# DLRM tower: three tables multiplied in plain fp32, small Pool pieces behind each gather with a wait, and a new order of late layers and relus

**Profiler page.** How to read it: one execution, slowest core, us unless ns; L and a number is a source line. 1 busy time by engine, 2 the same in 40 slices (tenths; PEclk the granted TensorE clock), 3 DMA queues, 4 the chain that set the end, 5 groups by cost and what they waited for, 6 DMA issues and landing times.

```text
span 90.0 us, 1548 instructions; the slowest of 8 cores (86.8 to 90.0 us)
## 1 busy us (share of the span) xinstructions
PE 62.2 (69%) x606; PEld 57.9 (64%) x606; DVE 45.6 (51%) x110; ACT 38.5 (43%) x85; POOL 45.0 (50%) x61
## 2 busy tenths in 40 slices
PE   0036089993780399669725996960999999499971
PEld 0023089982770399578615996951999999379960
DVE  1057999627930899969999000398000029900000
ACT  3109901584424042556280022399114429932231
POOL 0048799899989998999898986000000000000000
PEclk9999999999955558999997599997557999999999
DMA  1989999999999962111111212101000000000000
GB/s 21 188 209 297 292 311 341 326 320 314 322 324 308 303 234 64 31 33 29 55 33 29 58 29 66 29 0 16 14 4 0 0 7 0 12 11 0 7 0 0
DMA packets 2462, 10.43 MB, mean 116 GB/s; under 512 B 803, under 2 KB 1132, under 8 KB 1942
## 3 DMA queue, kind: packets, MB, share of 16 engines
q1 hardware_dynamic: 1374, 8.07, 29.8%
q0 software_dynamic: 1024, 2.10, 8.9%
q10 hardware_dynamic: 56, 0.15, 0.6%
HBM read 10.21 MB, written 0.00 MB: 114 GB/s over the span
## 4 chain that ended last, share of the span: by engine, by line
PE 38%; DVE 18%; POOL 15%; DMA 14%; issue 8%; ACT 3%; DVEq 0%
POOL emb L318 13%; DMA emb<-tbl,ids_ok 10%; DVE z L336 7%; PE hp L525 6%; PE hp L491 6%; DVE hot L441 6%; PE hp L493 5%; PE dots L512 5%; DMA ids_lim<-ids_cold 4%; PE dots L525 4%; DVE emb L328 3%; PE hp L535 2%; PE hp L523 2%; PE dots L523 2%; PE hp L528 1%
## 5 line engine op out<-in xcount | busy, mean ns | idle before, releaser
L318 POOL DMA_INDIRECT emb<-tbl,ids_ok x32 | 33.7, 1053 | 10.4 <-DVE ids_ok L427 5.1
L441 DVE TENSOR_SCALAR hot<-behind 128x512 fp32r<-128x512 f16 (+1 forms) x44 | 20.5, 537 | 1.4 <-ACT behind L347 1.4
L452 DVE TENSOR_TENSOR tab_lo<-raw,tab_hi 128x512 fp32r<-128x512 f32 (+1 forms) x20 | 14.7, 784 | 7.8 <-POOL tab_hi L312 4.0
L491 PE MATMUL hp<-hot,tab_hi 128*128 128x256 f32 x44 | 13.7, 338 | 3.7 <-issue 3.6
L491 PE MATMUL tp<-hot,tab_hi 128*128 128x256 f32 x42 | 13.7, 348 | 3.5 <-DVE tab_lo L452 3.3
L493 PE MATMUL tp<-hot,tab_lo 128*128 128x256 f32 x42 | 13.4, 341 | 0.0
L491 PEld LDWEIGHTS hp<-hot,tab_hi 128*128 128x128 f32 x44 | 10.6, 241 | 4.3 <-issue 4.3
L491 PEld LDWEIGHTS tp<-hot,tab_hi 128*128 128x128 f32 x42 | 10.5, 251 | 4.1 <-issue 4.1
L493 PE MATMUL hp<-hot,tab_lo 128*128 128x256 f32 x44 | 13.1, 325 | 0.0
L328 DVE COPY emb<-dots 10x160 f32<-10x160 f32 x8 | 2.5, 314 | 19.1 <-PE dots L512 19.0
L493 PEld LDWEIGHTS tp<-hot,tab_lo 128*128 128x128 f32 x42 | 10.6, 252 | 0.0
(11 more groups left out here) (50 smaller groups left out, 75.0 us busy)
## 6 DMA issues: line engine op xcount, KB each, us to landing
weights_sb<-weights SPq DMA_DIRECT2D x1, 2052.0 KB, 28.5
raw<-hot_tables SPq DMA_DIRECT2D x1, 1664.0 KB, 19.5
raw<-hot_tables SPq DMA_DIRECT2D x1, 1536.0 KB, 13.4
raw<-hot_tables SPq DMA_DIRECT2D x1, 1280.0 KB, 24.2
raw<-hot_tables SPq DMA_DIRECT2D x2, 512.0 KB, 7.2
emb<-tbl,ids_ok POOLq DMA_INDIRECT x32, 5.2
early_sb<-early SPq DMA_DIRECT2D x1, 192.0 KB, 7.6
hot_load_sb<-hot_load ACTq DMA_DIRECT2D x1, 147.3 KB
```

The lines of the kernel that those rows point to most:

```text
L318: nc.gpsimd.indirect_dma_start(emb[s][:, n, :], None, cold_tables[n], bass.IndirectOffsetOnAxis(ids_ok[:, s, n:n + 1], 0),).then_inc(gathe ...
L441: last = nc.vector.tensor_scalar(hot[j % NPLACE][:, BLK * at:BLK * (at + len(ts))].rearrange("p (t b) -> p t b", b=BLK), behind[:, ts[0]:t ...
L452: last = nc.vector.tensor_tensor(tab_lo[t % NLOW][:, c, :], raw_of(t)[:, c, :], tab_hi[t % NSPLIT][:, c, :].bitcast(F32), ALU.subtract)
L491: nc.tensor.matmul(bank[:, 0:BLK], tab_hi[t % NSPLIT][:, c, :], hot_chunk(t, c), start=(c == 0), stop=False)
```

**Old kernel.**

| | us |
|---|---|
| median of 3 executions | 91.22 (91.04 to 93.32) |
| profiled execution: time / span of the slowest core | 91.77 / 90.0 |
| PE, PEld busy | 62.2, 57.9 |
| DVE, ACT, POOL busy | 45.6, 38.5, 45.0 |
| first fill starts, tile 0's interaction starts | 11.55, 55.52 |
| tile 1's interaction starts, last layer-1 group of tile 1 ends | 71.67, 85.15 |

**Task.**

```python
e = jnp.stack([tbl_f[ids[:, f]] for f in range(26)], axis=1)    # 26 tables of 1000 to 125000 rows x 128
combined = jnp.concatenate([e, r_dense_x[:, None, :]], axis=1)  # (2048, 27, 128)
interact = jnp.einsum('bfd,bgd->bfg', combined, combined)
z = interact[:, TRIU_I, TRIU_J]                                  # the 351 dot products of pairs
h = jnp.concatenate([z, r_dense_x], axis=1)                      # (2048, 479)
h = jnp.maximum(h @ W_top1 + b_top1, 0.0)                        # 512
h = jnp.maximum(h @ W_top2 + b_top2, 0.0)                        # 256
y = h @ W_top3
```

**Patch.** Tables 0, 1 and 2 are no longer split: TensorE multiplies them in plain fp32 out of `raw`. The seven others are split by ScalarE (high) and VectorE (low) in three buffers, ScalarE looks three fills ahead rather than two, and GpSimd makes no high parts any more. GpSimd's zero pads and dense columns of `embT` are cut into 28 smaller pieces, one behind each gather from the third to the thirtieth, and after each piece GpSimd waits for it to be finished. The hot tables come before the cold ones in the order of features, and a cold group of four is now one step `k` of the direct dot products. After tile 0's interaction two blocks of its first layer run before the transpose group (1, 2), the two others before group (1, 3), and tile 1's interaction waits for that group's copy. Tile 1's relus are shared by ScalarE and VectorE, and its second layer starts when all its first relus are done. The parts of the diff left out define the same names and split `place` in two functions with the same copies.

```diff
-ORDER = [NF] + COLD + HOT
+ORDER = [NF] + HOT + COLD
...
-NSPLIT = 4
-NLOW = 3
-HIGH_BY_POOL = {4: 12, 6: 16, 8: 20}
-HIGH_CHUNKS = 2
-AHEAD = 2
-HIGH_BY_SCALAR = [t for t in range(NHOT) if t not in HIGH_BY_POOL]
-SPLIT_CH = max(NCH)
 NPLACE = 2
+NATIVE = [0, 1, 2]
+SPLIT = [3, 4, 5, 6, 7, 8, 9]
+assert sorted(NATIVE + SPLIT) == list(range(NHOT))
+NBUF = 3
+AHEAD = 3
+SPLIT_CH = max(NCH[t] for t in SPLIT)
...
 def direct_feature(j, k):
-    return FIRST_DIRECT + NDIRECT * j + k
-PADS_OF_TILE = 4
-PAD_BEHIND = [{4: 0, 5: 1, 6: 2, 7: 3}, {25: 0, 26: 1, 27: 2, 28: 3}]
-DENSE_BEHIND = {8: (0, 0), 9: (0, 1), 10: (1, 0), 11: (1, 1)}
+    return FIRST_DIRECT + NQ * k + j
+PAD_SIZE, DENSE_SIZE = 16, [32, 16]
+PIECES = ([("pad", 0, b) for b in range(0, P, PAD_SIZE)] + [("dense", 0, b) for b in range(0, P, DENSE_SIZE[0])]
+          + [("pad", 1, b) for b in range(0, P, PAD_SIZE)] + [("dense", 1, b) for b in range(0, P, DENSE_SIZE[1])])
+FIRST_PIECE = 2
+def pieces_until(kind, s):
+    return sum(1 for k, tile, _ in PIECES if k == kind and tile <= s)
...
-            return (tp, hp)[s][n][:, 0:P]
+            return (hp, tp)[s][n][:, 0:P]
...
-        def wait_high(engine, t):
-            if t in HIGH_BY_POOL:
-                engine.wait_ge(high_by_pool[t], -(-NCH[t] // HIGH_CHUNKS))
-            else:
-                engine.wait_ge(table_hi, HIGH_BY_SCALAR.index(t) + 1)
+            return raw[:, CH0[t]:CH0[t] + NCH[t], :]
+        def buffer_of(t):
+            return SPLIT.index(t) % NBUF
+        def wait_buffer(engine, t):
+            if SPLIT.index(t) >= NBUF:
+                engine.wait_ge(filled, FILL_OF[SPLIT[SPLIT.index(t) - NBUF]] + 1)
...
             def behind_gather(i):
-                for s in range(NTILE):
-                    if i in PAD_BEHIND[s]:
-                        size = P // PADS_OF_TILE
-                        b = P * s + size * PAD_BEHIND[s][i]
-                        nc.gpsimd.memset(embT[:, b:b + size, NF + 1:PITCH], 0.0).then_inc(pad_zero, 1)
-                if i in DENSE_BEHIND:
-                    s, h = DENSE_BEHIND[i]
-                    if i == min(DENSE_BEHIND):
+                if not 0 <= i - FIRST_PIECE < len(PIECES):
+                    return
+                kind, s, b = PIECES[i - FIRST_PIECE]
+                done = sum(1 for k, _, _ in PIECES[:i - FIRST_PIECE + 1] if k == kind)
+                if kind == "pad":
+                    samples = slice(P * s + b, P * s + b + PAD_SIZE)
+                    nc.gpsimd.memset(embT[:, samples, NF + 1:PITCH], 0.0).then_inc(pad_zero, 1)
+                    pool.wait_ge(pad_zero, done)
+                else:
+                    if done == 1:
                         pool.wait_ge(early_in, 16)
-                    b = P * s + P // 2 * h
-                    nc.gpsimd.tensor_copy(embT[:, b:b + P // 2, 0].rearrange("d (i e) -> d e i", e=2),
-                                          dense_t[:, b:b + P // 2].rearrange("d (e i) -> d e i", e=2)
-                                          ).then_inc(dense_put, 1)
-                for t, first in HIGH_BY_POOL.items():
-                    c = HIGH_CHUNKS * (i - first)
-                    if 0 <= c < NCH[t]:
-                        if c == 0:
-                            pool.wait_ge(tables_in[LOAD_OF[t]], 16)
-                            if t >= NSPLIT:
-                                pool.wait_ge(filled, FILL_OF[t - NSPLIT] + 1)
-                        chunks = slice(c, min(c + HIGH_CHUNKS, NCH[t]))
-                        nc.gpsimd.tensor_copy(tab_hi[t % NSPLIT][:, chunks, :], raw_of(t)[:, chunks, :]
-                                              ).then_inc(high_by_pool[t], 1)
+                    half, i0 = b // (P // 2), b % (P // 2) // 2
+                    n = DENSE_SIZE[s] // 2
+                    source = dense_t[:, P * s + P // 2 * half:P * s + P // 2 * (half + 1)].rearrange(
+                        "d (e i) -> d e i", e=2)
+                    samples = slice(P * s + b, P * s + b + DENSE_SIZE[s])
+                    nc.gpsimd.tensor_copy(embT[:, samples, 0].rearrange("d (i e) -> d e i", e=2),
+                                          source[:, :, i0:i0 + n]).then_inc(dense_put, 1)
+                    pool.wait_ge(dense_put, done)
...
             def make_high(t):
                 act.wait_ge(tables_in[LOAD_OF[t]], 16)
-                if t >= NSPLIT:
-                    act.wait_ge(filled, FILL_OF[t - NSPLIT] + 1)
-                nc.scalar.copy(tab_hi[t % NSPLIT][:, 0:NCH[t], :], raw_of(t)).then_inc(table_hi, 1)
+                wait_buffer(act, t)
+                nc.scalar.copy(tab_hi[buffer_of(t)][:, 0:NCH[t], :], raw_of(t)).then_inc(table_hi, 1)
...
-                while rounded < len(HIGH_BY_SCALAR) and FILL_OF[HIGH_BY_SCALAR[rounded]] - AHEAD <= n:
-                    make_high(HIGH_BY_SCALAR[rounded])
+                while rounded < len(SPLIT) and FILL_OF[SPLIT[rounded]] - AHEAD <= n:
+                    make_high(SPLIT[rounded])
                     rounded += 1
                 empty(n)
             for part in range(NPART):
                 place_dots(0, part)
+            act.wait_ge(weights_in, 16)
+            relu_first(0, 0, 1)
+            relu_first(0, 1, 2)
             empty(NEARLY)
-            act.wait_ge(weights_in, 16)
-            relu_first(0, 0)
-            relu_first(0, 1)
+            relu_first(0, 2, 3)
+            relu_first(0, 3, 4)
             empty(NEARLY + 1)
-            relu_first(0, 2)
-            relu_first(0, 3)
             for part in range(NPART):
                 place_dots(1, part)
-            relu_second(0)
-            relu_first(1, 0)
+            for n in range(NH2):
+                relu_second(0, n)
             output(0)
-            for m in range(1, NH1):
-                relu_first(1, m)
-            relu_second(1)
+            relu_first(1, 0, 1)
+            relu_first(1, 2, 3)
+            relu_second(1, 0)
             output(1)
...
             def make_low(t):
-                wait_high(dve, t)
-                if t >= NLOW:
-                    dve.wait_ge(filled, FILL_OF[t - NLOW] + 1)
+                dve.wait_ge(table_hi, SPLIT.index(t) + 1)
+                wait_buffer(dve, t)
                 half = NCH[t] // 2
                 for c in (slice(0, half), slice(half, NCH[t])):
-                    last = nc.vector.tensor_tensor(tab_lo[t % NLOW][:, c, :], raw_of(t)[:, c, :],
-                                                   tab_hi[t % NSPLIT][:, c, :].bitcast(F32), ALU.subtract)
+                    last = nc.vector.tensor_tensor(tab_lo[buffer_of(t)][:, c, :], raw_of(t)[:, c, :],
+                                                   tab_hi[buffer_of(t)][:, c, :].bitcast(F32), ALU.subtract)
                 last.then_inc(table_lo, 1)
+            def place_dots(s, part):
+                dve.wait_ge(interacted[s], part + 1)
+                place_rest(nc.vector.tensor_copy, s, part, (0, 1), rest_by_vector[s])
+                place_direct(nc.vector.tensor_copy, s, part, (0, 1), dots_by_vector[s])
             for j in range(NPAIR_HOT):
                 make_hot(j)
                 for t in pair_tables(j):
-                    make_low(t)
+                    if t in SPLIT:
+                        make_low(t)
             for s in range(NTILE):
                 for part in range(NPART):
-                    dve.wait_ge(interacted[s], part + 1)
-                    place(nc.vector.tensor_copy, s, part, (0, 1), rest_by_vector[s], dots_by_vector[s])
+                    place_dots(s, part)
+            for m in (1, 3):
+                dve.wait_ge(h1_full[1], m + 1)
+                nc.vector.tensor_scalar(h1[:, m, cols(1)], layer_bank(1, m), b1_sb[:, m:m + 1], 0.0, ALU.add, ALU.max
+                                        ).then_inc(h1_ready_vector, 1)
+            dve.wait_ge(h2_full[1], 2)
+            nc.vector.tensor_scalar(h2[:, 1, cols(1)], second_bank(1, 1), b2_sb[:, 1:2], 0.0, ALU.add, ALU.max
+                                    ).then_inc(h2_ready_vector, 1)
...
                     pe.wait_ge(hot_made, t // PAIR + 1)
-                    pe.wait_ge(table_lo, t + 1)
+                    if t in NATIVE:
+                        pe.wait_ge(tables_in[LOAD_OF[t]], 16)
+                    else:
+                        pe.wait_ge(table_lo, SPLIT.index(t) + 1)
                 else:
                     _, s, g = FILLS[n]
                     pe.wait_ge(gathered[s][g], 16 * PER_BANK)
                 before = [e for e in range(n) if fill_bank(e) is bank]
                 if before:
                     pe.wait_ge(emptied, before[-1] + 1)
-                if FILLS[n][0] == "O":
+                if FILLS[n][0] == "O" and t in NATIVE:
                     for c in range(NCH[t]):
-                        nc.tensor.matmul(bank[:, 0:BLK], tab_hi[t % NSPLIT][:, c, :], hot_chunk(t, c),
+                        last = nc.tensor.matmul(bank[:, 0:BLK], raw_of(t)[:, c, :], hot_chunk(t, c).bitcast(F32),
```

(115 more changed lines are left out.)

**Outcome.** The kernel now needs 2.4% more time.

| | before | changed |
|---|---|---|
| median, us | 91.13 (90.49 to 93.32, 4 executions) | 93.23 (92.61 to 94.07, 4 executions) |
| ratio to before | | 1.0241, 95% interval 1.0141 to 1.0341 |
| profiled execution: time, span of the slowest core | 91.77, 90.0 | 93.44, 91.5 |
| spans of the eight cores | 86.8 to 90.0 | 86.3 to 91.5 |

The account below looks back on a forecast made before the run. It took the twelfth gather, then a relay of engines, to bound the start, and nearly one line of steps behind the interaction. -2.2 + 0.8 + 1.1 + 0.25 = about -0.05, with about 0.5 more from clock: 90.7 us, range 88.0 to 93.2.

Parts of the forecast that it names:

- the early gain: Up to the first interaction: faster last one-hot matrices and an earlier table 7 high part start it about 2.2 us earlier.
- the tail: At the end: second layer waits about 0.4 us for the last first-layer relu, less 0.15 on VectorE; 0.25 us in the sum.
- the 0.15: At the end: the second relu of 0.38 us was to shrink by 0.15 us on VectorE.
- The middle: Behind the first interaction: group (1, 2) between layer blocks adds 0.76 us, the last group's bare copy 1.06 us.
- faster one-hot matrices: VectorE's last pair before the first interaction: about 0.43 us a matrix instead of 0.525 without casts, 1 us less.
- earlier high part of table 7: ScalarE before the first interaction: table 7's high part comes ahead of one group's copy, about 1 us earlier.
- Plain fp32 was hidden as argued: Tables 0 to 2: some 5 us more TensorE work at full clock, done by about 25 us, before the gather at 30.6.
- The feared case: TensorE at half clock through tables 0 to 2: table 3 ends near 34 us, total 94 us; no chance of its own given.
- The added 0.5 us for a higher clock in tables 4 and 5: Tables 4 and 5: shorter TensorE idle times may keep its clock up, worth about 0.5 us more on average.

**Why the prediction was wrong.**

The prediction was 90.7 us, 88.0 to 93.2; the kernel took 93.23, with a ratio of 1.0241.

**The main cause of the slowdown is the order behind the first interaction, and TensorE's gaps under the gathers are a second one of like size.** The new order put alone into the kernel before took 94.18 us against 91.56, a ratio of 1.0281 (1.0218 to 1.0344), so it costs 2.6 us. The gaps stand inside the first interaction; with the last eight gathers left out of the changed kernel they were gone, and it took 90.86 us instead of 93.23, of which some 0.7 us may be its earlier last copy. Against both stands a gain of 3.0 us at the start of the first interaction. Either cost taken away leaves a kernel that is a little faster than the one before: without the new order the ratio was 0.9874 (0.983 to 0.9917), and without the last gathers 0.9879 (0.9794 to 0.9963). The two halves of the change measured alone, +2.6 and -1.2 us, make +1.4, and the whole change measured +2.1; the intervals allow that, and the runs don't settle the rest.

**The step that failed: the early gain was carried through the first interaction in full, with nothing put down for what runs beside it.** The prediction said the first interaction would start about 2.2 us earlier and took all of that into its sum. The start came: the last copy ahead of it moved from 54.6 to 51.6 us (medians of eight cores), 3.0 us earlier. But in the kernel before, on the slowest core, the interaction began at 55.5 us, when GpSimd had begun its last gather at 54.8; in the changed one it began at 51.8, with the last gather at 54.35. On the four cores of one die TensorE then stopped again and again for about 0.4 to 0.5 us with nothing to wait for, and the stretch from the last copy to the placing of the dot products took 3.8 to 5.5 us instead of 2.76. The time is that of the slowest core, and this core had 2.75 us of it, against 3.7 us that it started earlier. The early part of the change put in alone brought 1.2 us (90.32 against 91.56), with gaps of the same size on the other die. The four cores of the unaffected die had the same gathers beside the same matmuls and no gaps, so the gathers are needed for the gaps but do not explain them; through which path they act stays open.

**A term that was mis-sized: the tail.** The prediction gave the end 0.25 us: 0.4 for the wait of the second layer, less 0.15 for a faster relu on VectorE. It measured 0.80 on every core. Before, the second layer's first matmuls covered the last relus of the first: they started 0.23 us behind the start of the last two first-layer records (84.76 to 84.99). Now TensorE stands 0.54 us for the last relu, nothing overlaps, and they start 0.92 us behind (85.50 to 86.42). No run shows the 0.15: VectorE's relu takes 0.36 us and ScalarE's 0.37, and TensorE waits 0.54 us for the last one rather than 0.46.

**The middle was about right.** The transpose group between the layer blocks and the bare copy of the last group were put at 0.76 + 1.06 = 1.8 us. The stretch between the two placings grew by 1.6 to 1.7 us between cores at like granted clocks (13.2 to 14.8 at 1.00; 16.1 to 17.75 at 0.79 and 0.81).

**The early gain had the right reason, and was larger.** The sum had 1 us for faster one-hot matrices and 1 us for an earlier high part of table 7, together put at 2.2. The matrices of the last pair took 0.36 us each instead of 0.525, once GpSimd's casts were gone, where 0.43 was predicted: 1.7 us for the ten. The high part of table 7 came 0.85 us earlier in the median (37.92 to 37.07). On the slowest core a part of this did not come through, because TensorE stood 2.56 us for a gather that landed at 44.3 us, after VectorE had made its last one-hot matrix at 42.5.

**Plain fp32 was hidden as argued.** On the slowest core tables 0 to 2 were done at 22.7 us, and TensorE then waited 3.04 us for the gather at 29.7. The feared case, table 3 ending near 34 us, did not come. With all ten tables split again, and no casts on GpSimd, the time was 93.81 us (ratio 1.0253), so plain fp32 is not what made the gain or the loss. The added 0.5 us for a higher clock in tables 4 and 5 did not come: on the slowest core, from the copy of the group ahead of table 4 to the copy of table 5 it took 5.1 us before (31.83 to 36.96) and 5.3 after (30.41 to 35.72).

**What the prediction did not look at: the wait behind each small piece of GpSimd's.** It is not the reason of the miss, but it matters. Without it the kernel took 112.24 us: the gathers came every 1.30 us instead of 1.42, and on cores of one die the engines were held up; on the slowest, TensorE did one matmul every 1.46 us from 27 to 38 us, and ScalarE began a copy 28 us after its matmuls had ended. With each piece cut in two and no wait, the gathers came every 1.32 to 1.45 us and the kernel took 104.63 us. The kernel before had no such wait, gathers about 1.6 us apart between its casts, and nothing of this size. Whether the wait or the pace is what counts stays open.

**What to carry to other kernels.**

Moving a dense stretch of matmuls earlier can put it under traffic that it used to follow, so look at what runs beside its new place, on every core, and not only at what it waits for. A gain at one point of the line is not a gain in the time until every later stretch has been compared too; here two costs of about 2.5 us each stood behind a gain of 3. A relu shared by two engines gains nothing if TensorE then waits for all of them before it starts; keep the wait at each operand, so that the first matmuls cover the last relus. Where a view calls TensorE's idle time "issue" in the midst of a run of matmuls with no waits, compare the dies and look for gathers.

**What the runs showed of the hardware.**

While GpSimd issued indirect gathers, other engines of a core were held back. TensorE's matmuls without any wait came one in 1.46 us in the worst case (core 5 of the kernel without the waits), and a copy of ScalarE came 28 us after the matmuls that it waits for. It struck mainly the cores of one die, and not always the same one: cores 0 to 3 in the changed kernel's profile, cores 4 to 7 with the early part alone and with all tables split. In the changed kernel the gaps end 0.6 to 1 us after GpSimd's last gather instruction (on the slowest core it runs from 54.35 to 55.30 us, and the last gap ends at 56.22). Through which path the gathers do this, and why one die, the runs don't tell. The Trainium skill, "Runtime: NRT & Kernel Launch", section on instruction fetch mechanics, says that a sequencer fetches its next block of instructions by a DMA queue of its own while it executes the current one, and that this is mostly hidden. No run here shows whether the fetch is the path. If it is, it was not hidden, with gaps of 0.4 us in the mild case and one matmul in 1.46 us in the severe one; ScalarE's late copy fits a late fetch or a late semaphore alike, and neither was tried.

VectorE's fp16 comparisons into fp32r of 128x512 took 0.525 us in the mean beside GpSimd's casts and 0.36 us beside its small memsets and copies. The mean hides how it comes about. In the kernel before, core 5, one of these instructions lasts 0.41 us when it meets no cast, and the two that meet one last 0.82 and 0.61 us, so a cast of 0.49 us costs 0.6 us. The Trainium skill, "SBUF — State Buffer", section on the two separate sides, says that GpSimd and a VectorE operation in a mode with two ports share a pair of ports by an exclusive lock, so that one waits for the whole of the other. The trace agrees for the casts. It does not for the small pieces: in the changed kernel, core 1, a memset of 0.37 us stands beside the matrices, and none of those ten lasts over 0.48 us.
